# Modulation column sums on VectorE, a new order of ScalarE, VectorE and GpSimd work in the attention slots, and idle TensorE products

## The diff under test

Five things are done. (1) sb's column sums go the way of the others: VectorE forms them (`mod_sum(3, ...)`, one tile in slot 0 and three in slot 1) and TensorE sums over partitions in slot 2; the 16 TensorE products of `mod_columns_whole` in slot 0 are gone. (2) Twelve products whose result nobody reads, `idle_products`, stand in their place. (3) ScalarE copies the hi parts of the early weight units behind q's tiles 0 and 1 instead of at the start of the slot, and takes the state copy and attention's hi part ahead of LayerNorm 2's hi part and of the unit of slot 14. (4) VectorE takes attention's lo part right after the residual, and in even slots the second normalisation behind the split of q's tile 1. (5) GpSimd takes the token sums ahead of the early units' sums, and the down unit's sums of slot 14 last in the slot.

```diff
@@ -506,17 +506,13 @@
             def slot(n):
 
                 pre, odd = divmod(n - PRE_SLOT, 2)
-                if odd and 0 <= pre < GU:
-                    pre_sums(pre)
-                if n == NCH - 2:
-                    pool.wait_ge(wf_done, GU + 1)
-                    for ins in down_sums(wf):
-                        chained(ins)
                 if not odd and 0 < pre <= GU:
                     pool.wait_ge(qk_lo, (n // 2 + 1) * 8 + KT)
                     pre_lo(pre - 1)
                 if n > 1:
                     token_sums(n - 2)
+                if odd and 0 <= pre < GU:
+                    pre_sums(pre)
                 if n == 1:
                     ln1_rstd(5)
                 if 0 < n < NCH - 5:
@@ -529,6 +525,10 @@
                         TT(wo_hl[:, 1, k, :], wo_in[:, k, :], wo_hl[:, 0, k, :], ALU.subtract).then_inc(wo_lo, 1)
                 if n > 0:
                     ln2_rstd(n - 1)
+                if n == NCH - 2:
+                    pool.wait_ge(wf_done, GU + 1)
+                    for ins in down_sums(wf):
+                        chained(ins)
 
             pool.wait_ge(pool_chain, 1)
             ln1_rstd(0, 2)
@@ -674,14 +674,13 @@
                 act.wait_ge(qk_done, v * 8 + i + 1)
                 nc.scalar.copy((qT, kT)[i // KT][:, 0, i % KT, v % 2 * UT:(v % 2 + 1) * UT], tile).then_inc(qk_hi, 1)
 
-            def pre_hi(i):
+            def pre_hi(i, part):
 
                 if i > 0:
                     act.wait_ge(pre_out, 32 * i)
                 act.wait_ge(ws_done, i + 1)
-                for part in range(2):
-                    nc.scalar.copy(pre_part(whi_pre, part).rearrange("p (j n) -> p j n", j=BLK),
-                                   unit_f32(wf_pre, part)).then_inc(whi_done, 1)
+                nc.scalar.copy(pre_part(whi_pre, part).rearrange("p (j n) -> p j n", j=BLK),
+                               unit_f32(wf_pre, part)).then_inc(whi_done, 1)
 
             def unit_hi(c, i, par, part):
 
@@ -727,24 +726,24 @@
                     if n == 2:
                         act.wait_ge(col_done, 2)
                     modulate2(n - 2)
-                if odd and 0 <= pre < GU:
-                    pre_hi(pre)
+                if n < NCH - 1:
+                    act.wait_ge(kv_mm, n + 1)
+                    act.wait_ge(Sc_done, n + 1)
+                    nc.scalar.copy(kv[:, :], B[5][:, 0:KT * HD]).then_inc(kv_done, 1)
+                att_hi(n)
+                if n > 1:
+                    hi2(n - 2)
+                if n == 4:
+                    mod_rows(1)
                 if n == NCH - 2:
                     act.wait_ge(v_mm, NCH)
                     for part in range(2):
                         unit_hi(0, GU, 0, part)
-                if n < NCH - 1:
-                    act.wait_ge(kv_mm, n + 1)
-                    act.wait_ge(Sc_done, n + 1)
-                    nc.scalar.copy(kv[:, :], B[5][:, 0:KT * HD]).then_inc(kv_done, 1)
-                if n > 1:
-                    hi2(n - 2)
-                att_hi(n)
-                if n == 4:
-                    mod_rows(1)
                 if n < NCH - 2:
                     for i in (range(0, 6), range(6, 8))[n % 2]:
                         qk_out(n // 2 + 1, i)
+                        if odd and 0 <= pre < GU and i < 2:
+                            pre_hi(pre, i)
                         if n == 0 and i == 2:
                             act.wait_ge(bga_done, 1)
                             nc.scalar.activation(bias16, bga, ACT.Copy, scale=W_SCALE * ATT_SCALE).then_inc(bias_hi, 1)
@@ -1147,7 +1146,9 @@
                                                ALU.mult).then_inc(wo_f, 1)
                     normalise1(4)
                     att_lo(0)
-                    for i in range(4):
+                    split_qk(1, 0)
+                    mod_sum(3, range(1))
+                    for i in range(1, 4):
                         split_qk(1, i)
                     dve.wait_ge(bias_hi, 1)
                     V.scalar_tensor_tensor(bias16[64:P, :], bga[64:P, :], W_SCALE * ATT_SCALE, bias16[64:P, :], ALU.mult,
@@ -1160,14 +1161,14 @@
                     stats1(n + 5)
                 if n > 0:
                     residual(n - 1)
+                    att_lo(n)
                 if n == 1:
+                    mod_sum(3, range(1, KT))
                     normalise1(5)
                 if 0 < n < NCH - 5:
                     normalise1(n + 5)
-                if n > 0:
+                if n > 0 and not (n % 2 == 0 and n < NCH - 2):
                     ln2_normalise(n - 1)
-                if n > 0:
-                    att_lo(n)
                 if n == 5:
                     dve.wait_ge(mod_row, 2)
                     guard(gb_bc, gt[0], gt[1])
@@ -1177,6 +1178,8 @@
                     v = n // 2 + 1
                     for i in (range(0, 6), range(6, 8))[n % 2]:
                         split_qk(v, i)
+                        if i == 1:
+                            ln2_normalise(n - 1)
                 if n < NCH - 2 and n % 2 == 1:
                     if n == 1:
                         mod_sum(4, range(2))
@@ -1346,31 +1349,18 @@
 
             def mod_row_mm(j):
 
-                pe.wait_ge(colsum_done, 2 * j + 3)
+                pe.wait_ge(colsum_done, 3 * j + 3)
                 T_.matmul(B[6 + j], ones[:, :], colsum[3 * j + 2], start=True, stop=True).then_inc(mod_mm, 1)
 
             def mod_columns(j, ln):
 
-                pe.wait_ge(colsum_done, j + 1 - j // 4)
+                pe.wait_ge(colsum_done, j + 1)
                 for k in range(KT):
                     w = colsum[j][:, k * P:(k + 1) * P]
                     if ln == 1:
                         w = colsum[j].rearrange("p (j q two) -> p j two q", j=2, two=2)[:, k // 2, k % 2, :]
                     col = j % 3 * KT + k
                     ins = T_.matmul(B[(5, 7)[ln]][:, col:col + 1], w, ones[:, 0:1], start=True, stop=True)
-                ins.then_inc(col_mm, 1)
-
-            def mod_columns_whole(j, ln):
-
-                pe.wait_ge(in_wmod[j % 3], 16 * (j // 3 + 1))
-                pe.wait_ge(silu_done, 1)
-                for k in range(KT):
-                    col = j % 3 * KT + k
-                    for q in range(KT):
-                        w = wm_in[j % 3][:, q, k * P:(k + 1) * P]
-                        if ln == 1:
-                            w = wm_in[j % 3][:, q, :].rearrange("p (j q two) -> p j two q", j=2, two=2)[:, k // 2, k % 2, :]
-                        ins = T_.matmul(B[(5, 7)[ln]][:, col:col + 1], w, sil[:, q:q + 1], start=q == 0, stop=q == KT - 1)
                 ins.then_inc(col_mm, 1)
 
             def transpose4(bank, src, landed):
@@ -1515,6 +1505,12 @@
                                         stop=(r == R - 1 and k == KT - 1), skip_group_check=True)
                 ins.then_inc(av_mm, 1)
 
+            def idle_products():
+
+                for k in range(12):
+                    T_.matmul(B[7][:, 0:UT], wqkv_hl[:, 0, 0, k % KT, 0:P], wqkv_hl[:, 0, 1, k % KT, 0:UT],
+                              start=k == 0, stop=k == 11)
+
             def slot(n):
 
                 state = n < NCH - 1
@@ -1526,6 +1522,7 @@
                 if state:
                     transpose_k(n)
                 if n == 2:
+                    mod_columns(3, 1)
                     mod_columns(4, 1)
                 scores(n)
                 if n == 2:
@@ -1545,7 +1542,7 @@
                     pe.wait_ge(mod_row, 1)
                 read_state(n)
                 if n == 0:
-                    mod_columns_whole(3, 1)
+                    idle_products()
                 elif state:
                     state_update(n)
                 read_chunk(n)
```

## What the kernel has to compute

```python
mod = (silu(c) @ wmod).reshape(1, 6, 1, 512)
sa, ca, ga, sb, cb, gb = (mod[:, j] for j in range(6))
ga, gb = guard(ga), guard(gb)                 # sign * max(|g|, 0.25)
h = layernorm(x) * (1 + ca) + sa
q, k, v = heads(h @ Wqkv + bqkv)              # 16 heads of 32
# per block i of 64 tokens, S = decayed state
o = (q k^T * intra_decay) v + (q * q_decay) S
S = blk_decay * S + (k * k_decay)^T v
x = x + ga * (o @ Wout + bout)
h = layernorm(x) * (1 + cb) + sb
x = x + gb * ((gelu(h @ Wg^T) * (h @ Wu^T)) @ Wd^T)
```

## Baseline

| | |
|---|---|
| median of 3 runs | 1174.65 us (1174.2 to 1175.1) |
| the profiled execution | 1174.88 us, span 1173.1 us |
| TensorE busy | 1147.3 us (98%) |
| VectorE, ScalarE, GpSimd busy | 945.4 (81%), 622.1 (53%), 415.8 us (35%) |
| chain that ended last | PE 91%, DVE 4%, POOL 2%, ACT 1% |
| TensorE busy, 40 to 240 us | 196.1 of 200 us |
| TensorE busy, 260 to 280 us | 17.99 of 20 us |
| TensorE busy, 280 to 440 us | 160.0 of 160 us |
| granted clock, 40 to 60 us; 60 to 440 us | 0.83; 1.00 |
| granted clock, 49.4 to 52.0 us | 0.53 |
| twelve products of 256 columns in the MLP part (L1590 x12 in the chain) | 1.31 us |

### Its profile

One profiled execution on the slowest core, in us unless ns is written; L12 is line 12 of the kernel. 1 busy time (PEld: TensorE's weight loads), 2 busy tenths in 40 slices (PEclk: granted clock), 3 DMA queues, 4 the chain that ended last, 5 costly groups with the idle time before them and its releaser, 6 DMA issues.

```text
span 1173.1 us, 29438 instructions
## 1 busy us (share of the span) xinstructions
PE 1147.3 (98%) x11828; PEld 979.0 (83%) x11828; DVE 945.4 (81%) x1542; ACT 622.1 (53%) x1193; POOL 415.8 (35%) x478
## 2 busy tenths in 40 slices
PE   5999999999999999999999999999999999999998
PEld 4766767666888888888888888888888888888887
DVE  8787877778888797889779877988797889779654
ACT  7445556555655555555545555555454556555442
POOL 1322344446434253335224422434242434235000
PEclk9899999999999999999999999999999999999999
DMA  9400111123001011011001100101010111000011
GB/s 351 170 2 13 46 44 40 51 90 118 27 19 37 20 37 32 23 37 37 18 20 37 36 24 31 37 19 36 20 37 18 36 32 42 18 19 1 14 59 73
DMA packets 26208, 53.40 MB, mean 46 GB/s; under 512 B 2032, under 2 KB 4080, under 8 KB 25840
## 3 DMA queue, kind: packets, MB, share of 16 engines
q1 hardware_dynamic: 26096, 51.93, 13.2%
HBM read 44.06 MB, written 7.86 MB: 44 GB/s over the span
## 4 chain that ended last, share of the span: by engine, by line
PE 91%; DVE 4%; POOL 2%; ACT 1%; issue 1%; ACTq 0%; POOLq 0%; DVEq 0%
PE banks L1579 49%; PE banks L1590 24%; PE banks L1386 4%; PE banks L1387 4%; PE banks L1388 4%; PE banks L1378 1%; PE banks L1513 1%; PE banks L1504 1%; PE banks L1686 1%; PE banks L1465 0%; PE banks L1373 0%; DVE stage L940 0%; PE banks L1492 0%; PE banks L1360 0%; DVE h L1059 0%
## 5 line engine op out<-in xcount | busy, mean ns | idle before, releaser
L1579 PE MATMUL banks<-h,wb 128*128 (+1 forms) x2688 | 299.1, 273 | 2.1 <-ACT banks L797 1.6
L1579 PE MATMUL banks<-h,wa 128*128 (+1 forms) x2688 | 299.1, 273 | 0.0
L1579 PEld LDWEIGHTS banks<-h,wb 128*128 128x128 f16 x2688 | 262.4, 98 | 33.7 <-ACT banks L797 2.2
L1579 PEld LDWEIGHTS banks<-h,wa 128*128 128x128 f16 x2688 | 262.6, 98 | 31.4
L1244 DVE SCALAR_TENSOR_TENSOR mp<-mp,banks 128x512 f32<-128x512 f32 x128 | 84.7, 686 | 51.5 <-ACT mp L821 49.0
L1386 PE MATMUL banks<-wa 128*128 128x256 f16 (+1 forms) x320 | 96.0, 300 | 4.6 <-DVE wb L1011 2.5
L1203 DVE SCALAR_TENSOR_TENSOR xs<-banks,xs 128x512 f32<-128x512 f32 (+1 forms) x124 | 98.6, 816 | 1.5 <-PE banks L1590 1.5
L1387 PE MATMUL banks<-wa 128*128 128x256 f16 (+1 forms) x320 | 95.9, 300 | 0.0
L1388 PE MATMUL banks<-wa 128*128 128x256 f16 (+1 forms) x320 | 95.8, 299 | 0.0
L1590 PE MATMUL banks<-ht,dec 128*128 128x256 f16 x480 | 91.6, 273 | 0.0
L1590 PE MATMUL banks<-wa,mp 128*128 128x256 f16 x672 | 91.6, 273 | 0.0
(11 more groups left out here) (204 smaller groups left out, 2212.5 us busy)
## 6 DMA issues: line engine op xcount, KB each, us to landing
stage<-codes SPq DMA_DIRECT2D x48, 256.0 KB
stage<-scales SPq DMA_DIRECT2D x48, 256.0 KB
h<-wmod SPq DMA_DIRECT2D x6, 1024.0 KB, 12.7
xs<-x SPq DMA_DIRECT2D x8, 512.0 KB, 12.6
out<-xs SPq DMA_DIRECT2D x16, 256.0 KB, 2.3
wa<-w SPq DMA_DIRECT2D x2, 1792.0 KB, 7.8
h<-wqkv SPq DMA_DIRECT2D x3, 1024.0 KB, 14.2
w<-wb SPq DMA_DIRECT2D x4, 448.0 KB, 2.9
```

The lines of the kernel that those rows point to most:

```text
L1579: ins = T_.matmul(out_, w[ws], h[hs], start=start and m == 0 and th == 0 and k == 0, stop=False, skip_group_check=True)
```

## Timing with the edit

New time over old: 0.9942, so faster.

The change takes the kernel from 1174.83 us to 1167.91 us (medians of 4 runs each), a ratio of 0.9942 with a 95% interval of 0.9928 to 0.9957. The prediction was 1167.7 us, within 1164 to 1172. The profiled execution took 1168.01 us with a span of 1166.2 us, 6.9 us less than the span before; TensorE's busy time went from 1147.3 to 1142.1 us, VectorE's from 945.4 to 949.1.

What follows compares the result with a forecast made beforehand. TensorE was taken to bound the kernel, busy all the time from 280 us on. Slots 0 to 2 net 3 us, plus 2.3 and 1.6, gave about 7 us, so 1167.7 us, range 1164 to 1172.

Steps and rivals of the forecast that it cites:

- The chain of slot 0: Slot 0: chunk reads start about 3.3 us earlier, and a held clock saves about 2 us more; together about 5 us.
- The idle products: Slot 0: twelve idle products in place of the column products cost about 1.3 us at full clock.
- VectorE in slots 1 and 2: Three added sums of up to 0.77 us fall into slot 1, VectorE busy 7.09 of 8 us: 1.3 us TensorE wait.
- Slots 6 to 12: TensorE's 3.6 us in 5 waits for q's splits go with the new order; counted as 2.3 us gain.
- Slot 14: Transposes' 1.7 us wait for the normalisation behind the down sums goes, as those now come last; counted as 1.6 us gain.

## Afterwards

### Why the prediction was right, and where two of its terms cancelled

**The cause of the gain.** The kernel became 6.9 us faster (1174.8 to 1167.9 us). 5.4 us came from slot 0, where 16 one-column fp32 products (32 instructions in the trace) had held TensorE for 4.73 us, and the granted clock had fallen to half within them and stayed there behind them. With only these narrow products put back (their result unused) the kernel took 1173.6 us; with wide idle products that held TensorE equally long, the clock stayed at 1.00 in slot 0 and slot 1 came 3.31 us late instead of 5.47. So 3.3 us are the time held and 2.1 us the clock. Another 3.0 us came from slots 6, 8 and 10, and hung on a single move of VectorE: with the second normalisation put back ahead of q's splits the kernel took 1171.8 us, and those slots were as long as before and 0.18 us more each. Against these gains stand 0.9 us for the added products in slot 2 and 0.7 us at the end of attention.

**The chain of slot 0: right.** The prediction said that the reads of the chunk could start 3.3 us earlier, that the half-speed stretch was worth 2 us, and together about 5. Measured: 3.3, 2.1 and 5.4. It read two rows rightly together: a long group of products on the chain, and a clock column that falls within it and not behind an idle time. With the narrow products put back TensorE was busy for 1.00 of 1.00 us at 45 to 46 us, and the granted clock was 0.50. The Trainium skill ("TensorE: Matmul & The Clock Gate", Part 1: The HAM clock gate) says that "the default state is throttled, and activity releases the throttle". The trace shows the half clock beside a full busy column, so here that column was no sign of a full clock.

**The idle products: right in cost, without effect.** They were taken at 1.3 us and took 1.42, in a place where TensorE waits for the mask product anyway. Without them the kernel took 1167.7 us and the clock stayed at 1.00. In that trace, for the clock of slot 0 it was enough that the narrow products were gone.

**VectorE in slots 1 and 2: wrong.** The prediction added 1.3 us of TensorE wait for three sums of 0.76 us in slot 1, because VectorE was busy there for 7.09 of 8 us. Slot 1 to slot 2 became 0.93 us longer, which is the added products alone (8 more, 0.89 us for 8 of them before, L1363 x16 in 1.83 us now). What failed is the step from a share to a wait. VectorE's old list of slot 1 had a wait of its own (for GpSimd, 0.44 us before the normalisation) and a v tile to wait for at the end (0.38 us). Two of its instructions before the change:

```profile
68.55 0.55 DVE L978 TENSOR_SCALAR ht<-xs,small 128x512 f32<-128x512 f32 x1 [0.44 <-POOL small L435]
...
74.12 0.69 DVE L1039 SCALAR_TENSOR_TENSOR wb<-banks,ab 128x512 f32<-128x512 f32 x1 [0.38 <-PE banks L1388]
```

Both waits are gone after the change, and TensorE, busy for all of 60 to 80 us, waited for none of VectorE's results. The busy share alone says how much more fits before the engine is full. The wait follows from when the item is due.

**Slots 6 to 12: right mechanism, term too small.** 2.3 us were forecast and 3.0 measured, and that in three slots (31.9 to 30.9 us for each even slot and the odd one beside it), with 0.15 in slot 12. 2.5 us of it are three waits for q's splits that are gone; the rest is time recorded as busy on TensorE (30.99 to 30.82 us for each pair of slots), which no run explains. It was VectorE's new place for the normalisation that took the waits off. GpSimd's new order did not bring its rstd sooner: it ended 11.5 us into slot 6, and 9.9 us into it before the change. The normalisation before and after, with what its engine waited for (from the view of one line's instructions):

```profile
L978 DVE TENSOR_SCALAR ht<-xs,small x16: 545/546/2341, 68.6 to 296.3; 128x512 f32<-128x512 f32 x16
its engine sat idle before it (us, times) until:
  POOL small L435: 19.5, 16
```

```profile
L977 DVE TENSOR_SCALAR ht<-xs,small x16: 531/539/2334, 65.3 to 289.4; 128x512 f32<-128x512 f32 x16
its engine sat idle before it (us, times) until:
  POOL small L435: 1.9, 2
```

VectorE had stood still for 19.5 us ahead of its 16 normalisations, and now stands for 1.9. Only some 3 us of that was TensorE's; the rest had been hidden. ScalarE's copies of the hi parts between q's tiles, for which the prediction took something off, cost nothing: after the change TensorE waits for no split from 130 to 240 us.

**Slot 14: wrong in sign.** The prediction counted 1.6 us, nearly the whole wait for chunk 13's normalisation, because the down unit's sums come last. That normalisation did come earlier, but by less: TensorE's transposes of chunk 13 start 9.36 us after those of the slot's beginning, instead of 10.30. In the kernel after, an unexplained gap of 1.1 us lies just ahead of them; in the runs without idle products, with the narrow and with 44 wide ones there is no such gap or one of 0.3 us, and TensorE waits 0.6 to 1.1 us for this normalisation. And the step stopped there, at the first wait, and did not follow the moved work on. The sums come later on GpSimd, so ScalarE copies their hi parts later, at 268.3 to 270.1 us, directly ahead of the modulation of chunk 13. ScalarE and GpSimd after the change:

```profile
268.29 1.78 ACT L694 CAST wa<-ht 128x1024 f16<-128x1024 f32 x2 [2.63 <-POOL ht L460]
269.97 1.50 ACT L631 ACTIVATE hc<-banks,mcol 128x128 f32<-128x128 f32 x4
```

```profile
271.55 0.46 POOL L441 TENSOR_TENSOR hc<-hc 128x128 f32<-128x128 f32 x1 [3.35 <-ACT hc L631]
...
273.71 0.55 POOL L435 TENSOR_TENSOR small<-small 128x1 f32<-128x1 f32 x1
```

GpSimd waits 3.35 us for that modulation, the rstd of chunk 14 stands behind chunk 13's token sums, and VectorE normalises from 274.30 us on, in 2.33 us beside GpSimd's lo parts instead of the usual 0.54. TensorE has begun the gate products at 272.34 and waits 1.57 us for it. Lateness and slowness both went into that wait. Before the change the same normalisation took 2.34 us too, and TensorE waited for none of it; and in 0.54 us it would have ended at 274.84 us, 0.3 us before TensorE asked for it (an estimate from these times). The end of attention became 0.69 us longer instead of 1.6 shorter. With ScalarE's two copies moved behind the modulation the kernel took 1166.6 us and the wait was gone. The end of attention was then 18.19 us long, against 19.55 before the change: 1.36 of the predicted 1.6 us were there to be had, and the place of two copies in ScalarE's list took them.

**Why the total came out.** The forecast terms were 5 - 0.9 - 1.3 + 2.3 + 1.6 = 6.7; the measured ones are 5.4 - 0.9 + 0 + 3.1 - 0.7 = 6.9. An error of 2.3 us at the end of attention was made up by 1.3 in slot 1, 0.8 in slots 6 to 12 and 0.4 in slot 0. The largest term and its mechanism were right; that the total came within 0.2 us, with two steps wrong, is luck.

**What stays open.** TensorE has a gap of 0.3 to 1.2 us in the scores of slot 15 that no engine explains ("issue" in the view of waits); it is there in six of the eight traces with varying length, also where the orders are those of before. What in the narrow products the clock answers to (one column, fp32, or the weight loads) is not shown, as the wide ones that were set against them differ in all three. Nor does the clock fall alike in each execution. Of 34 further executions of the kernel before, measured beside the experiments, 27 took 1174.4 to 1176.1 us and seven 1172.6 to 1173.0, with a mean granted clock of 0.998 to 0.999 instead of mostly 0.997. Two of the ten with the narrow products put back were as much faster, at 1171.4 and 1171.7 us. The 2.1 us between the groups is the size of the clock's share in slot 0, but none of the faster executions was traced.

### What to carry to other kernels

Read the clock column beside the chain. Here a stretch in which TensorE was fully busy at half clock held one-column fp32 products, and moving most of that work to VectorE paid twice, 3.3 us for the time held and 2.1 us for the clock. When an item is moved to the end of a list, follow it through the engine that works on it next, to what stands behind it there; the first wait that goes is not the gain. A nearly full engine took three more sums without harm here, as it had waits of its own to give up and the results were not yet due. So compare when an item is due with when it comes, and not shares.

### What the runs showed of the hardware

- 32 fp32 matmul instructions of one column (128x1, weights 128x128) kept TensorE busy for 4.8 us without a gap, and the granted clock went from 1.00 to 0.50 within them, at about 45 us, and back at about 51.8 us, in the traces of both kernels that have them. A shorter group of the same form, 16 instructions in 1.83 us in slot 2 of the kernel after, left it at 1.00. 44 fp16 products of 256 columns in the same place, 4.91 us, left it at 1.00, and so did a stop of 0.7 us.
- It fell elsewhere behind short stops with little work around them, and not in each execution. With only the sums and the idle products changed, it went to 0.50 behind a stretch with TensorE busy for 0.34 of 1.30 us, at a cost of 1.3 us. With the 44 wide products it went to 0.50 behind the wait of 1.9 us in the first gate products and cost 1.4. With the narrow products back, a wait of 1.9 us at the same place left it at 1.00, and so did the wait of 1.57 us in the kernel after.
- The normalisation, a `tensor_scalar` over 128x512 fp32 in SBUF, takes 0.54 us, but 2.33 us where GpSimd's lo parts (128x1024 fp16 out of fp32) start beside it, at 274.3 us after and at 281.2 us before. The Trainium skill ("GPSIMD Engine Reference", 1. Specifications) says that GpSimd's SBUF interfaces are shared with VectorE, with contention for VectorE instructions in a 2-port performance mode or with two SBUF inputs. The trace agrees with a contention, by its factor of four; whether this instruction ran in such a mode, no run here shows.
